# Order of sums, values and maximum units within an attention group

**Profile.** One profiled execution on the slowest core, in us unless ns is written; L12 is line 12 of the kernel. 1 busy time (PEld: TensorE's weight loads), 2 busy tenths in 40 slices (PEclk: granted clock), 3 DMA queues, 4 the chain that ended last, 5 costly groups with the idle time before them and its releaser, 6 DMA issues.

```text
span 1167.9 us, 18548 instructions
## 1 busy us (share of the span) xinstructions
PE 1059.1 (91%) x5894; PEld 707.1 (61%) x5894; DVE 651.1 (56%) x1921; ACT 459.0 (39%) x847; POOL 382.5 (33%) x436
## 2 busy tenths in 40 slices
PE   6737979998999999999999799999999989999897
PEld 1624546555677756665677556565677656664685
DVE  3734575554766566654745366655755565762522
ACT  0533444542422455453322346453322454552321
POOL 1004533531112446451202356451112546451101
PEclk9757998989999999999999899999999999999999
DMA  9831442341001242321010242331010423221000
GB/s 357 291 92 28 106 93 66 70 137 37 10 16 22 64 56 42 42 65 37 10 28 10 66 56 34 50 65 37 10 27 11 91 28 50 34 28 37 10 1 36
DMA packets 33018, 68.61 MB, mean 59 GB/s; under 512 B 4532, under 2 KB 7604, under 8 KB 31828
## 3 DMA queue, kind: packets, MB, share of 16 engines
q1 hardware_dynamic: 30616, 58.48, 22.6%
q10 hardware_dynamic: 2304, 8.91, 2.9%
HBM read 37.71 MB, written 4.24 MB: 36 GB/s over the span
## 4 chain that ended last, share of the span: by engine, by line
PE 42%; issue 12%; DMA 7%; DVE 2%; POOL 2%; ACT 2%; SPq 0%; POOLq 0%; ACTq 0%; DVEq 0%
PE ps L1187 7%; DMA qh<-mrow_sb 6%; PE ps L1031 5%; PE ps L1032 5%; PE ps L1033 5%; PE ps L998 5%; PE ps L1211 3%; PE ps L1039 3%; PE ps L1007 3%; PE ps L1046 3%; PE ps L1094 2%; DMA raw<-st 1%; POOL h_lo L708 1%; PE ps L1014 1%; ACT mrow_sb L903 0%
## 5 line engine op out<-in xcount | busy, mean ns | idle before, releaser
L1264 DVE CUSTOM_DVE_ANT_0 ps<-ps,mask 128x512 f32<-128x512 f32 (+3 forms) x512 | 239.8, 518 | 165.9 <-PE ps L1007 158.5
L909 ACT ACTIVATE pts<-ps 128x512 f32<-128x512 f32 (+2 forms) x384 | 197.5, 526 | 174.8 <-PE ps L1033 164.2
L1031 PE MATMUL ps<-qh,k_hi 128*128 128x512 f32 (+2 forms) x384 | 182.5, 475 | 34.3 <-DMA qh<-mrow_sb 27.9
L830 POOL TENSOR_SCALAR_AFFINE_SELECT pts<-pts 128x256 f32<-128x256 f32 x256 | 101.4, 407 | 290.8 <-ACT pts L909 290.2
L821 POOL TENSOR_TENSOR ql<-raw,qh 96x1024 fp32r<-96x1024 f32 x64 | 152.2, 2380 | 46.5 <-ACT qh L896 46.4
L1007 PE MATMUL ps<-k_hi,qh 96*128 96x512 f32 (+3 forms) x512 | 133.9, 341 | 18.2 <-ACT qh L896 10.0
L1032 PE MATMUL ps<-qh,k_lo 96*128 96x512 f32 (+2 forms) x384 | 144.7, 377 | 0.0
L1033 PE MATMUL ps<-ql,k_hi 96*128 96x512 f32 (+2 forms) x384 | 143.8, 374 | 0.0
L1007 PEld LDWEIGHTS ps<-k_hi,qh 96*128 96x128 f32 x512 | 87.4, 191 | 57.0 <-issue 24.8
L1031 PEld LDWEIGHTS ps<-qh,k_hi 128*128 128x128 f32 x384 | 77.5, 202 | 71.5 <-issue 25.6
L1094 PE MATMUL ps<-g_sb,ut_sb 128*128 128x512 f32 x256 | 112.8, 594 | 2.6 <-DVE ut_sb L1282 2.6
(11 more groups left out here) (153 smaller groups left out, 1581.2 us busy)
## 6 DMA issues: line engine op xcount, KB each, us to landing
raw<-st SPq DMA_DIRECT2D x96, 256.0 KB, 5.6
wo_g<-wo ACTq DMA_DIRECT2D x8, 1024.0 KB, 6.8
x_sb<-x SPq DMA_DIRECT2D x4, 1024.0 KB, 5.3
x_res<-x SPq DMA_DIRECT2D x4, 1024.0 KB, 5.1
out<-ut_sb SPq DMA_DIRECT2D x16, 256.0 KB, 2.0
gate_raw<-wg SPq DMA_DIRECT2D x1, 2752.0 KB, 23.7
up_raw<-wu SPq DMA_DIRECT2D x1, 2752.0 KB, 13.7
down_raw<-wd SPq DMA_DIRECT2D x1, 2560.0 KB, 17.4
```

The costliest lines, as they stand in the source:

```text
L909: act.activation(p_of(kc, h0, nh), ps_of(kc, nh, i % 3), ACT.Exp, scale=SCALE).then_inc(e_done, 1)
L1031: pe.matmul(o, k_hi[:, k], qh[:, h0:h0 + nh, kc * P:], start=True, stop=False)
L1264: dve.tensor_tensor_reduce(ps[:, bank, off:off + n], ps[:, bank, off:off + n], mask[:, S - n:S], 1.0, NEG, ALU.add, ALU.max, mt[:, h * TC ...
```

**Timings so far.**

- median of three runs: 1172.12 us
- the profiled execution's own time: 1169.92 us
- its span: 1167.9 us
- TensorE busy: 1059.1 us (91%)
- VectorE, ScalarE, GpSimd busy: 651.1, 459.0, 382.5 us
- mean granted clock of TensorE: 0.951
- TensorE waiting for DMA qh<-mrow_sb, at L1031: 27.9 us, 28 times, longest 4.2 us
- DMA raw<-st, 256 KB, issue to landing (median): 5.6 us
- DMA wo_g<-wo, 1024 KB, issue to landing (median): 6.8 us

**Reference program.**

```python
scores = jnp.einsum('bqhd,bkhd->bhqk', q_full, k_full) * softmax_scale
scores = jnp.where(causal[None, None], scores, jnp.finfo(scores.dtype).min)
attn = jax.nn.softmax(scores, axis=-1)
out = jnp.einsum('bhqk,bkhd->bqhd', attn, v).reshape(B, S, H * VD)
return out @ wo.T
```

**Modification.** The four sums of a group follow its last score unit in one run; then come M 0, the five maximum units 5 to 9 of the next group, and the four values. Maximum units 5, 6 and 7 use the three score banks and 8 and 9 the two banks they had, so each waits for the exponentials or the maxima that last used its bank; the next group's first three score units wait for the maxima of units 5 to 7. In the first batch G stands after S 4 instead of after S 9, with its copy and the next load on ScalarE, and VectorE's ternary weights of the down projection stand ahead of maximum unit 5.

```diff
-MAX_BANK = (4, 3)
+MAX_BANK = (4, 3, 4, 3, 4, 0, 1, 2, 3, 4)
@@
-PE_GROUP = [("S", 0), ("S", 1), ("M", 1), ("S", 2), ("S", 3), ("X", 0), ("S", 4), ("S", 5), ("X", 1), ("S", 6),
-            ("S", 7), ("D", 0), ("S", 8), ("D", 1), ("X", 2), ("S", 9), ("G", 0), ("D", 2), ("S", 10), ("D", 3),
-            ("S", 11), ("D", 4), ("U", 0), ("V", 0), ("U", 1), ("V", 1), ("M", 0), ("D", 5), ("D", 6), ("U", 2),
-            ("V", 2), ("U", 3), ("D", 7), ("D", 8), ("V", 3), ("D", 9)]
+PE_GROUP = [("S", 0), ("S", 1), ("M", 1), ("S", 2), ("S", 3), ("X", 0), ("S", 4), ("G", 0), ("S", 5), ("X", 1), ("S", 6),
+            ("S", 7), ("D", 0), ("S", 8), ("D", 1), ("X", 2), ("S", 9), ("D", 2), ("S", 10), ("D", 3),
+            ("S", 11), ("D", 4), ("U", 0), ("U", 1), ("U", 2), ("U", 3), ("M", 0), ("D", 5), ("D", 6), ("D", 7),
+            ("D", 8), ("D", 9), ("V", 0), ("V", 1), ("V", 2), ("V", 3)]
@@ ScalarE, batch
-                        if i == 9 and first:
+                        if i == 4 and first:
                             act.wait_ge(gw_used, ONE + g + 1)
@@ TensorE, batch
                             if i < 2 and g > 0:
-                                pe.wait_ge(d_red, (u + 1) * N_RED - (2, 0)[i])
+                                pe.wait_ge(d_red, (u + 1) * N_RED - (0, 2)[i])
                             elif i == 1 and not first and g == 0:
                                 pe.wait_ge(yp_done, ONE + b * TC)
+                            elif 5 <= i < 8:
+                                pe.wait_ge(e_done, (u + 1) * N_S + i - 7)
                             elif i >= 2:
-                                pe.wait_ge(d_red, (u + 1) * N_RED + MAX_END[i - 2])
-                            maxes(b, g + 1, i, MAX_BANK[i % 2])
+                                pe.wait_ge(d_red, (u + 1) * N_RED + MAX_END[i - 2 if i < 5 else i - 5])
+                            maxes(b, g + 1, i, MAX_BANK[i])
                         elif kind == "S":
@@
+                            if i < 3 and g > 0:
+                                pe.wait_ge(d_red, u * N_RED + MAX_END[5 + i])
                             scores(b, g, i)
@@ VectorE, batch
                         for k in range(N_MAX):
-                            maxes(b, g + 1, k, MAX_BANK[k % 2])
-                    if first:
+                            if first and k == N_MAX // 2:
+                                ternary_down(g)
+                            maxes(b, g + 1, k, MAX_BANK[k])
+                    elif first:
                         ternary_down(g)
```

**Effect.** New time over old: 0.9727, so faster.

The changed kernel takes 1145.72 us (median of four runs, 1137.82 to 1146.42); the kernel before took 1175.63 us beside it (1171.95 to 1181.01). The ratio is 0.9727, with a 95% interval from 0.9663 to 0.9791: about 32 us less, 25 to 40 by the interval. The two profiled executions lie closer together, 1169.92 and 1146.42 us, with spans of 1167.9 and 1144.7 us. What follows splits those 23.2 us.

The account below looks back on a forecast made before the run. The prediction took TensorE to bound the kernel (busy 91% of the span). Gains of 12 us in the first batch and 4 us in four transitions, less 4 us for the clock, gave -12 us: 1160 us, range 1142 to 1180.

Parts of the forecast that it names:

- bringing the transpose of the maxima forward by 0.9 us: Batches two to four: 18 transitions gain nothing, the row probably queuing behind three query transfers; otherwise 28 transitions give 25 us.
- the figure that the prediction named: Strongest way to end not faster: 0.38 us wait grows to about 1.3, lowering the clock in 18 transitions; 18 us more, 1174.
- these waits: Between the five maximum units, TensorE's waits on VectorE, which the change removes; no separate size given.
- the row stands behind those transfers because it shares their queue: Between groups: three query transfers issued earlier on the same queue probably hold the row of maxima; nothing ahead of them moves.
- The first batch's term: First batch, waits of 2.13, 3.21 and 1.24 us while the wo load competes: 2 us for six transitions, 12 us.
- The last transition of each batch: Four transitions without query transfers ahead of the row: the earlier transpose gains 0.9 us each, 4 us.
- longer waits would lower the clock more often: TensorE's longer idle stretches lower its clock a little more often: 4 us back.
- the sum: Whole kernel: gains of 4 us and 12 us, with 4 us back for the clock, giving -12 us.

**Why the prediction had the direction right, and too small a sum.**

The kernel became faster by 25 to 40 us (ratio 0.9727, interval 0.9663 to 0.9791); 12 us had been forecast. The main cause shown is in the first batch, which gives 15.4 of the 23.2 us between the two profiled executions: its groups took 157.85 us and take 142.45. There the load of the next group's wo and wv, 1.1 MB, used to go out at the same time as the three transfers of rotated queries, which stand ahead of the small row of maxima that the next scores wait for. The change sends the load several microseconds earlier, so it is through before those transfers begin. With the early G (the fold of wv and wo) and load alone, in the old order of sums and values, the query transfers landed in 5.6 us instead of 8.9, the first batch's groups took 142.70 us, and the kernel took 0.9924 of its time before (0.9876 to 0.9973).

The early load is not the only cause. With the load issued late again in the changed kernel, the first batch's groups took 147.39 us, still 10.5 less than before, so there the two parts overlap and either alone brings most of the gain. Over the whole kernel, all beside the kernel before at 1166.94 us, the early G and load alone took 9.0 us off, the new order with the load late 14.5 (1152.45 us), and both, with the row of maxima issued from another engine's queue, which moved nothing, 20.1 (1146.87 us).

Point by point:

- That bringing the transpose of the maxima forward by 0.9 us would gain nothing in batches two to four, because the row comes behind the query transfers: right. The period of an undisturbed group is 18.6 us after 18.7, and the wait ahead of the first score grew from 0.38 to about 1.3 us, the figure that the prediction named. When the row was issued ahead of the third query transfer, the new order came out 0.87 us a group faster than the old (17.24 against 18.11 us) and the kernel took 1104.52 us. Even that is not the earlier transpose, since in neither of these two did the score wait for the row: the five maximum units hold TensorE for 1.44 us in one run and for 2.16 us when split up. The prediction named these waits and gave them no price.
- That the row stands behind those transfers because it shares their queue, which the prediction called probable: wrong. Issued from another engine's queue it came no earlier (1146.87 us, wait 1.25 us). The engines were at work on the transfer already handed to them, and the row's packets ran when that one was done, whichever queue they came from. The Trainium skill agrees in part, in "DMA: Bandwidth & Descriptors", section "Issuing engines are not separate DMA queues": copies started by different engines run on the same 16 DMA engines, and spreading them saves only issue time. It also says that such copies interleave; here none of the row's packets ran before the third transfer began to close (the row from 695.83 us, the closing from 695.80).
- The first batch's term, 12 us for six transitions at 2 us each: right in sum, 12.2 us in the profile, by the mechanism named (the load competes). The 2 us were put down without a working, so the size is in part luck: the first transition gained nothing, the others 1.5 to 3.5 us. The waits themselves shrank less than that; the granted clock over the whole batch's groups rose from 0.91 to 0.96, and the old stretch has more groups that start at the lower level (first matmul 0.8 us in place of 0.5).
- The last transition of each batch, which has no query transfers: 4 us forecast for the four, 0.9 us each; 7.1 us in the profile. In the three later batches it went from 16.55, 17.64 and 16.28 us to 15.64, 15.63 and 15.35. Two of these are 0.9 us, the size forecast by another way than the one forecast: no wait for the row stood there before, so an earlier row could gain nothing, and the pauses in the maximum units went. The third batch's and the first's (19.76 to 16.54 us) are larger; the granted clock was lower there before the change only (0.90 and 0.86, against 1.00).
- That longer waits would lower the clock more often and cost 4 us: not borne out. The 18 transitions with query transfers took 1.0 us longer in this pair of profiles. Over the three profiles of each order that have the row behind the query transfers, they took 345.4 to 348.8 us in the old order and 343.2 to 346.5 in the new, with waits three times as long.
- What the sum left out: 5.1 us between the batches, 3.0 of them a shorter wait of TensorE at the loop's turn. That wait was 5.6 to 5.9 us in all four profiles of the old order and 2.3 to 2.6 us in all four of the new, so it goes with the order of the pieces. By what means was not tried. The traces give a hint and no more: in the old order a 16 KB transfer of instructions runs within that wait and ends 1.8 to 1.9 us ahead of the first score (655.69 to 656.87 us, before 658.65), and in the new order the one like it starts only after that score (642.74 us, after 642.63). The other 2.1 us are scatter as far as is known.

The step that failed is therefore the sum, outside the first batch's six transitions: it put nothing at the loop's turn (3.0 us measured), took 4 us back for the clock where the runs show no such cost, and had 4 us for the last transitions (7.1 measured, part of it the clock). In the profiled spans 12.2 us for the six transitions, 7.1 for the last ones and 5.1 between the batches, less 1.0, make up the 23.2 to within 0.2. The timed medians differ by more, 30 us. The medians of the kernel before lay between 1166.9 and 1177.7 us in the three sets of runs, so part of this may be the spread of that kernel; it stays open.

**What to carry to other kernels.**

When a small transfer ends a critical chain, look at what the DMA engines are doing when it is issued, not at the queue it is in: time saved on the compute engine only turns into a longer wait while a bulk transfer is in front (18.7 to 18.6 us a group here), and is worth its size once the small one is issued ahead of the bulk (18.11 to 17.24 us). A load inside a pipelined stage is worth issuing where the DMA engines stand idle, even when its consumer is far off. Two changes that hide each other are told apart only by a table of both.

**What the runs showed of the hardware.**

- Three 256 KB transfers within the on-chip memory followed each other at 2.06 us each (closing at 691.7, 693.75 and 695.80 us), while the wo load from HBM, alone on the engines, moved at up to 437 GB/s. A 4 KB transfer issued on another queue 0.5 us ahead of the second closing came only behind the third (from 695.83 us on). With idle engines such a transfer's packets began 1.33 us behind its issue (649.33 to 650.66 us), so it met the third already at work.
- The last packet was not the landing: the row's packets ran at 695.83 to 696.1 us, and its semaphore came at 697.3 to 697.5.
- Waits of 1.2 to 1.3 us in every group did not lower TensorE's granted clock as a rule: in the third batch after the change four groups in a row with such waits (681.88 to 756.27 us) kept their periods at 18.5 to 18.6 us, at a granted clock of 1.00.
